# Clearing scratch tables from another queue and another engine in a two-layer graph network

### Which function is being tuned?

```python
gathered = edge_vals[:, None] * x[col]                    # layer 0: row = src, col = dst
ax = segment_sum(gathered, row, num_segments=12500)
x = layernorm(x + ax @ W + b)
neigh = segment_sum(h[src], dst); u_edge = segment_sum(e_ij, dst)   # layer 1: h = x
u = neigh + u_edge
out = relu(u @ W1 + b1) @ W2 + b2 + h
x = layernorm(x + layernorm(out) * gamma + beta)
```

### What does the change do?

SyncE issues the ten clears of `lines` in place of ScalarE: six in `prepare`, the three small ones of the last bucket among them, and four (`LATER`) in `sort_edges`, behind the loads of the first four windows. GpSimd clears `ut` in four quarters in the last buckets of `bucket_norm`, in place of VectorE in `gather_edges`; `ut` is therefore allocated earlier. In `gather_edges`, ScalarE no longer waits for `lines_bounded` ahead of all indices, but only ahead of those that gather lines; VectorE sets the spare line and bounds the lines after its first two compares, and SyncE's loads come in another order.

```diff
+QUARTERS = 4
+LATER = 4
@@ Sorting
-        self.clears = 0
+        self.clears = len(clears_of(s))
+        self.soon = self.clears - LATER
+def clears_of(s):
+    full = s.buckets - 1
+    some = [(s.cleared_from(0), ROOM - s.cleared_from(0), b, min(b + 16, full)) for b in range(0, full, 16)]
+    return [(first, min(P, ROOM - first), full, full + 1) for first in range(s.cleared_from(full), ROOM, P)] + some
+
+def clear_lines(engine, s, sorting, lines, some):
+    for first, count, low, high in some:
         to = lines[0:s.buckets * ROOM, :].rearrange("(b k) c -> k b c", k=ROOM)
+        engine.dma_start(to[first:first + count, low:high, :],
+                         sorting.empty[0:count, :].unsqueeze(1).to_broadcast([count, high - low, LINE]))\
             .then_inc(sorting.lines_cleared, 16)
@@ prepare, sync
             sp.dma_start(sweight[:], weight_sets).then_inc(set_weights_loaded, 16)
+            sp.wait_ge(empty_set, 1)
+            clear_lines(sp, s, sorting, lines, clears_of(s)[0:sorting.soon])
@@ prepare, scalar
-            clear_lines(act, s, sorting, lines)
             act.wait_ge(rows_zeroed, 16)
@@ sort_edges, sync
             for m in range(TURNS):
                 load(m, m)
+            clear_lines(sp, s, sorting, lines, clears_of(s)[sorting.soon:])
@@ bucket_norm, gpsimd
                 pool.tensor_tensor(xin[:, q], xin[:, q], kept.b_all[:], ALU.add).then_inc(biased, 1)
+                if isinstance(n, int) and n < whole + QUARTERS:
+                    low = (n - whole) * s.buckets * P // QUARTERS
+                    pool.memset(ut[:, low:low + s.buckets * P // QUARTERS], 0.0).then_inc(sums_cleared, 1)
             each(pool, one)
+            pool.wait_ge(sums_cleared, QUARTERS)
@@ gather_edges, sync
             load_attr(0, 0)
-            load_attr(1, 1)
             load_rows(0, 0)
             load_rows(1, 1)
+            load_attr(1, 1)
+            load_own(0, 0)
             sp.wait_ge(bare_set, 1)
             sp.dma_start(x1_lines[s.buckets * ROOM:s.buckets * ROOM + 1, :], bare[:]).then_inc(bare_stored, 16)
-            load_own(0, 0)
@@ gather_edges, scalar
                 if lines:
+                    act.wait_ge(lines_bounded, 1)
                     act.activation(index[:, q, 0:LISTS], kept.lines[:, bass.ds(at * LISTS, LISTS)], ACT.Copy).then_inc(index_ready, 1)
@@
-            act.wait_ge(lines_bounded, 1)
             for n in range(3):
                 indices((n, n, 0, n))
@@ gather_edges, vector
-            dve.memset(bare[:], 0.0).then_inc(bare_set, 1)
-            dve.memset(ut[:], 0.0).then_inc(sums_cleared, 1)
@@
-            dve.tensor_scalar(kept.lines[:], kept.lines[:], float(s.buckets * ROOM), None, ALU.min).then_inc(lines_bounded, 1)
@@
             heat((0, 0, 0, 0), 0)
             heat((0, 0, 0, 0), 1)
-            dve.wait_ge(sums_cleared, 1)
+            dve.memset(bare[:], 0.0).then_inc(bare_set, 1)
+            dve.tensor_scalar(kept.lines[:], kept.lines[:], float(s.buckets * ROOM), None, ALU.min).then_inc(lines_bounded, 1)
             steps(one)(dve)
```

More of the change, by code:

```diff
@@ L167, in __init__ @@
         self.lines_cleared = sem("lines_cleared")
-        self.clears = 0
-def clear_lines(engine, s, sorting, lines):
-    def clear(first, count, buckets):
+        self.clears = len(clears_of(s))
[6 more added lines that the diff above has]
+    for first, count, low, high in some:
         to = lines[0:s.buckets * ROOM, :].rearrange("(b k) c -> k b c", k=ROOM)
-        engine.dma_start(to[first:first + count, buckets, :],
-                         sorting.empty[0:count, :].unsqueeze(1).to_broadcast([count, buckets.stop - buckets.start, LINE]))\
+        engine.dma_start(to[first:first + count, low:high, :],
+                         sorting.empty[0:count, :].unsqueeze(1).to_broadcast([count, high - low, LINE]))\
             .then_inc(sorting.lines_cleared, 16)
[L178 to L184, removed]
 def prepare(nc, s, kept, sorting, edge_sets, vectors, x1_rows, lines):
@@ L1112, in _, with bucket_norm @@
             dve.wait_ge(general_ready, 1)
-def bucket_norm(nc, s, kept, x, lines, x1_rows):
+def bucket_norm(nc, s, kept, x, lines, x1_rows, ut):
     with ExitStack() as ctx:
@@ L1149, in bucket_norm @@
         lo_kept = sem("b_lo_kept")
+        sums_cleared = sem("b_sums_cleared")
         block = ctx.enter_context(nc.Block())
@@ L1359, in gather_edges @@
         used = sem("r_used")
-        sums_cleared = sem("r_sums_cleared")
         sums_added = sem("r_sums_added")
@@ L2218, in _ @@
         def _(act):
-            act.wait_ge(sorting.lines_cleared, 16 * sorting.clears)
+            act.wait_ge(sorting.lines_cleared, 16 * sorting.soon)
 def reload_rows(nc, s, kept, x1_rows, x1_sb):
@@ L2278, in gnn @@
         kept.signals = Signals(nc)
+        ut = ctx.enter_context(nc.sbuf_tensor("ut", [P, s.buckets * P], F32))
         with nc.If(general() > 0):
@@ L2286, in gnn @@
         with nc.Else():
-            bucket_norm(nc, s, kept, x, lines, x1_rows)
+            bucket_norm(nc, s, kept, x, lines, x1_rows, ut)
         kept.signals.clear()
         kept.signals = Signals(nc)
-        ut = ctx.enter_context(nc.sbuf_tensor("ut", [P, s.buckets * P], F32))
         with nc.If(general() > 0):
```

### What does the profiler show before the change?

How to read it: one execution, slowest core, us unless ns; L and a number is a source line. 1 busy time by engine, 2 the same in 40 slices (tenths; PEclk the granted TensorE clock), 3 DMA queues, 4 the chain that set the end, 5 groups by cost and what they waited for, 6 DMA issues and landing times. The chain is left out here.

```text
span 3584.7 us, 85015 instructions
## 1 busy us (share of the span) xinstructions
PE 3043.0 (85%) x27502; PEld 2931.3 (82%) x27502; DVE 2468.4 (69%) x4900; ACT 1392.2 (39%) x4298; POOL 2011.3 (56%) x1848
## 2 busy tenths in 40 slices
PE   0788888888888888699999588888999979999997
PEld 0787888888788888688888478888888879999996
DVE  3788888888888887577777433344555547777885
ACT  0566666666666666122222122222333312222221
POOL 1566666666666666122212477777777777676540
PEclk9889888888988888899999799999999989999998
DMA  9233333333333323788888366666666657767762
GB/s 339 104 150 149 148 149 149 149 149 147 151 147 149 120 102 120 242 278 273 275 268 283 113 192 208 198 211 201 213 211 211 211 170 233 237 220 238 235 230 86
DMA packets 334000, 686.77 MB, mean 192 GB/s; under 512 B 42260, under 2 KB 120980, under 8 KB 333910
## 3 DMA queue, kind: packets, MB, share of 16 engines
q1 hardware_dynamic: 193352, 393.68, 31.8%
q0 software_dynamic: 84352, 245.17, 20.7%
q10 hardware_dynamic: 56206, 46.80, 4.0%
HBM read 388.30 MB, written 297.18 MB: 191 GB/s over the span
## 5 line engine op out<-in xcount | busy, mean ns | idle before, releaser
L1527 POOL DMA_INDIRECT r_rows<-x_rows,r_index x896 | 845.5, 944 | 340.4 <-issue 273.5
L825 PE MATMUL a_ps_rows<-a_window,a_at_hot 128*128 128x128 f32 x3808 | 614.3, 312 | 177.2 <-DVE a_at_hot L1032 172.8
L825 PEld LDWEIGHTS a_ps_rows<-a_window,a_at_hot 128*128 128x128 f32 x3808 | 540.3, 219 | 198.6 <-issue 142.2
L752 POOL DMA_INDIRECT lines<-a_rows,a_target x476 | 507.8, 1067 | 337.9 <-ACT a_rows L912 276.8
L912 ACT ACTIVATE a_rows<-a_ps_rows,a_weight 128x128 f32<-128x128 f32 x1904 | 543.5, 370 | 304.4 <-PE a_ps_rows L825 300.0
L1193 PE MATMUL b_ps_ax<-b_hot,b_part 128*128 128x128 f32 x3920 | 463.0, 278 | 47.0 <-DVE b_hot L1253 46.8
L1193 PEld LDWEIGHTS b_ps_ax<-b_hot,b_part 128*128 128x128 f32 x3920 | 447.1, 193 | 58.8 <-DVE b_hot L1253 31.5
L1773 DVE TENSOR_SCALAR r_at_hot<-r_ps_at,r_node_of 128x512 f32<-128x512 f32 x295 | 221.5, 751 | 368.3 <-PE r_ps_at L1544 349.5
L1586 PE MATMUL r_ps_sum<-r_hot,r_attr 128*128 128x128 f32 x3332 | 422.3, 278 | 40.4 <-DVE r_hot L1757 27.1
L1586 PEld LDWEIGHTS r_ps_sum<-r_hot,r_attr 128*128 128x128 f32 x3332 | 397.3, 194 | 40.7 <-issue 27.2
L696 POOL TENSOR_TENSOR a_picked<-a_hot,a_own_rank 128x1372 f32<-128x1372 bf16 x119 | 322.2, 2707 | 185.8 <-DVE a_picked L960 179.6
(11 more groups left out here) (175 smaller groups left out, 4794.8 us busy)
## 6 DMA issues: line engine op xcount, KB each, us to landing
b_part<-lines SPq DMA_DIRECT2D x98, 1320.0 KB, 7.9
r_attr<-edge_attr_dram SPq DMA_DIRECT2D x118, 896.0 KB
x_lines<-r_stage SPq DMA_DIRECT2D x98, 768.0 KB
x_lines<-empty_line SPq DMA_DIRECT2D x98, 512.0 KB
lines<-empty_line ACTq DMA_DIRECT2D x6, 4224.0 KB, 31.5
r_rows<-x_rows,r_index POOLq DMA_INDIRECT x896
a_window<-x_dram SPq DMA_DIRECT2D x119, 64.0 KB, 1.8
lines<-a_rows,a_target POOLq DMA_INDIRECT x476
```

Source lines behind the costliest of these rows:

```text
L752: pool.indirect_dma_start(lines, bass.IndirectOffsetOnAxis(target[:, q, g:g + 1], 0), rows[:, q, g, :], None)\
L825: done = pe.matmul(ps_rows[g % 2][:, r * P:(r + 1) * P], at_hot[:, g, r * P:(r + 1) * P], window[:, q, :], start=True, stop=True)
L1527: pool.indirect_dma_start(rows[:, q, t, :], None, x1_rows, bass.IndirectOffsetOnAxis(index[:, q, t:t + 1], 0)).then_inc(rows_gathered[q], 16)
```

### How fast was the old version?

| what | value |
|---|---|
| median of 3 runs | 3584.4 us (3580.86 to 3586.0) |
| profiled execution | 3586.49 us, span 3584.7 us |
| granted TensorE clock, mean | 0.931 |
| PE busy | 3043.0 us (85%) |
| DVE busy | 2468.4 us (69%) |
| POOL busy | 2011.3 us (56%) |
| ACT busy | 1392.2 us (39%) |
| HBM read, written | 388.30 MB, 297.18 MB |

### What did the forecast say?

The prediction took three places standing one behind another as setting the end: the start, the sums and layer 1. Their terms summed as 3584.4 - 35.5 + 2 - 16.5 = 3534.4 us, with a range of 3523 to 3547.

### What happened to the run time?

The edit saved 1.2% of the run time.

The changed kernel takes 3540.03 us (median of 4 runs, 3537.78 to 3543.67), against 3583.18 us for the kernel before on the same chip. The ratio is 0.988, with a 95% interval of 0.9863 to 0.9897: 43 us less. The two profiled executions lie further apart than the medians (3586.49 and 3537.78 us), so the medians are used for the total and the traces for the places.

What follows compares the result with a forecast made beforehand.

Steps and rivals of the forecast that it cites:

- That the gains of separate stages add up: Whole kernel: start, sums and layer 1 stand one behind another on the path to the end, so gains and costs add.
- When the sorting starts: Start: SyncE free at about 35.5 us, GpSimd's first sorting instruction at about 37 instead of 73.61, 36.5 us earlier.
- What the wait for the clears costs: Start, ahead of the first scatter: scatter due at 81.5 us, just when the clears land; 1 us lost.
- Clearing the sums on GpSimd: Last buckets: GpSimd clears while waiting for inputs, but VectorE's 2.82 us compare can stretch or be held; 2 us charged.
- Layer 1's first gather: Head of layer 1: indices no longer wait behind the 10.51 us memset; gather at about 1998.5 us, 16.5 us earlier.
- The way to the other side: Late sorting windows give back the start, the shared GpSimd-VectorE port costs layer 1's gain: 3586 us; chance of slower 0.01.

### Why was the prediction right, and which of its terms were off?

The changed kernel was forecast at 3534 us, in a range of 3523 to 3547, and measured at 3540.03. The main cause of the gain is that the sorting no longer waits until ScalarE's queue has taken all ten clears of the lines. With that part alone the kernel took 3552.55 us against 3581.97, 29.4 of the 43 us. The rest comes from the head of layer 1: from 3552.55 to 3540.03, 12.5 us, measured on two chips on which the kernel before took 3581.97 and 3583.18 us.

- **That the gains of separate stages add up: right, to within a few microseconds.** In the kernel before, the changed one and four variants of it the stretch from the first gather to the end was 1569.5 to 1571.8 us long, and that from the first scatter to the last normalization of layer 0 was 1868.0 to 1873.5 us. With SyncE's clears alone the first scatter came 30.0 us earlier, and 29.4 us were found at the end.
- **When the sorting starts: mis-sized.** The forecast had SyncE's queue free at about 35.5 us and the sorting at 37. The queue was free at 2.19 + 25.28 = 27.47 us, so VectorE, which finishes at about 33, decided, and the sorting started at 34.27 us. The estimate took over the 3.6 MB that the ten clears had left under way when ScalarE's queue was free; the last four of those are small, under 1 MB together. Of some 17 MB issued by 27.47 us (inputs, weights and six clears, the large ones last) the DMA engines had moved about 9.3 (267, 376 and 387 GB/s in the first three windows), so over 7 MB stayed queued. The trace of the kernel before holds the better measure: at 59.19 us, when its sixth large clear had been issued, about 7.4 of 29.2 MB were still queued. This term gave 39.3 us and not 36.5. The DMA engines moved 372 to 388 GB/s from 10 to 78 us in both kernels, whichever queue fed them. By the Trainium skill, "DMA: Bandwidth & Descriptors", section "Issuing engines are not separate DMA queues", DMAs of all engines end on the same 16 DMA engines; the trace agrees. The same section calls the time to initiate a DMA usually small beside the DMA; here the measurement differs and decides: issuing ten clears held ScalarE's queue for 67.35 us, of about 76.5 until the engines had moved them.
- **What the wait for the clears costs: the term that missed.** The forecast charged 1 us, with clears landing at 81.5 us just as the first scatter is due. The last one landed at 84.3, and the first scatter followed at 87.76 us. Between sorting start and first scatter lay 53.5 us instead of 44.5, so by the forecast's own sum the wait took 9 us. With the wait moved to the third set of edges the first scatter came at 76.62 us, 42.1 us behind the sorting's start, so the wait held it for 11.1 us, and the 44.5 us were 2.3 too long; why is not known. That kernel took 3531.73 us, 8.3 less than the changed one on another chip and 6.7 less than the best other variant on its own. The two errors leave the start at 30.3 us in the trace instead of 35.5.
- **Clearing the sums on GpSimd: 2 us were charged, about 0.5 were paid, and another operation paid them.** VectorE's 2.82 us compare kept its length. What was held is its normalization, 0.35 us long alone and 0.70 to 1.27 us beside the four clears. From the ninth-last to the fourth-last normalization of layer 0, which spans the clears, the changed kernel took 26.6 us, and three kernels without clears on GpSimd 26.0 to 26.3. The price hangs on how the two fall together: with the wait for the clears of the lines moved to the third set, the normalizations took 1.72 to 3.10 us and the stretch 29.9 us, about 3.8 more than without.
- **Layer 1's first gather: right in mechanism, 1.2 us too high.** The gap from the last normalization to the first gather fell from 23.8 to 8.5 us, 15.3 us and not 16.5, and 12.5 us were found in the medians. But the forecast did not say that the edits overlap. With the sums cleared by VectorE again, but ScalarE's first indices not waiting for the bounded lines, the kernel took 3538.43 us; with the clear on GpSimd and that wait back, 3542.24 us. Either edit gives nearly all, since either takes the 10.51 us clear off the path to the first gather. The GpSimd clear therefore buys nothing beside the free indices.
- **The way to the other side: it did not come.** The windows, queued behind the first clears, came in time: ScalarE's first rows for the scatter started 39.96 us behind the sorting's start (74.23 - 34.27), before 39.95 (113.56 - 73.61).

### What carries over to other kernels?

When a stage waits for a long DMA issue, find out what else must be over at that time: here the issue was 67 us, VectorE 33 us, and the third limit, the transfer itself, came back as a wait of 9 to 11 us that no longer hid behind the start-up. Two edits that take the same operation off one path don't add up; measure each alone, and keep the cheaper. Here that is the one that lets the indices go: by the traces the fastest kernel, 3531.73 us, would gain up to 3.8 us more if VectorE cleared the sums in layer 1 again. That is an estimate; it was not run. A wait for a bulk clear belongs at the first write that can touch what is cleared last, not ahead of the whole loop. Where that is depends on the data: the kernel with the moved wait scatters two sets of 512 lines ahead of it, and a full bucket is cleared from its line 512 on, the last one from 320. Sources spread at random over 98 buckets come nowhere near that; a graph whose first edges share one bucket could.

### What did the runs show of the hardware?

A clear of 3136 columns took GpSimd 2.71 us, four of them 10.84 us, about what VectorE needs for the whole (10.51 us). The Trainium skill, "GPSIMD Engine Reference", section "4.1 Engine selection", calls elementwise work with one input on GpSimd roughly line-rate; a clear reads no input, and here it came out alike.

VectorE's normalization (128x128 f32) that met such a clear ended 0.07 to 0.08 us behind the clear's end, in all twelve cases of three kernels, whether that made it 0.63 us long or 3.10. The 2.82 us compare of 128x2560, which ran beside the same clears, kept its length.

The wait for the clears also cost clock. In the changed kernel TensorE did nothing from 85.55 to 96.74 us, and its granted clock was 0.50 from 90 to 100 us (the 1.2 GHz level). With the wait moved, TensorE was busy for 2.32 us of the 4 from 86 us on, and the clock was 1.00 (2.4 GHz) to 100 us. From 100 to 120 us it was 0.74 there and 0.87 in the changed kernel, so part of this came back. How much of the 8.3 us is clock and how much the wait itself wasn't taken apart.

The issue of a 4224 KB clear held SyncE's queue for about 11 us (10.96, 11.62) once the queue was well filled, as long as such a clear takes at 388 GB/s (4.33 MB / 388 GB/s = 11.1 us). But the 264 KB clear issued behind three of them, at 62.40 us, held it just as long, 11.76 us. So an issue did not last as long as its own transfer; it lasted as long as the transfer of a large clear ahead of it. When a large clear's issue ended, some 7.5 MB were still to be moved (7.6 at 27.47 us; 7.4 at 59.19 us in the kernel before). What fills the queue, bytes or something else, isn't shown.
